# Attention on one core: the order of the query tiles in which the score maxima are taken

**Profile.** One profiled execution on the slowest core, in us unless ns is written; L12 is line 12 of the kernel. 1 busy time (PEld: TensorE's weight loads), 2 busy tenths in 40 slices (PEclk: granted clock), 3 DMA queues, 4 the chain that ended last, 5 costly groups with the idle time before them and its releaser, 6 DMA issues. The chain is left out here.

```text
span 1717.7 us, 35960 instructions
## 1 busy us (share of the span) xinstructions
PE 1464.0 (85%) x13008; PEld 881.4 (51%) x13008; DVE 1118.3 (65%) x2638; ACT 696.8 (41%) x942; POOL 437.3 (25%) x733
## 2 busy tenths in 40 slices
PE   4787799999999888579999989999977874597797
PEld 3444466665666544224434334343326772597697
DVE  3898355555555579578778777877818755455467
ACT  2221222222222145556656646656653432524314
POOL 1444100000000144422222222132223441707402
PEclk8899799999999899859999999999988986799899
DMA  3200000000000034431121121110013216311203
GB/s 110 58 1 1 1 1 0 0 0 0 0 0 0 21 107 151 137 60 27 20 40 20 21 35 26 20 29 12 2 34 114 88 42 164 68 50 52 51 4 52
DMA packets 91968, 69.47 MB, mean 40 GB/s; under 512 B 50080, under 2 KB 72480, under 8 KB 91552
## 3 DMA queue, kind: packets, MB, share of 16 engines
q1 hardware_dynamic: 91808, 67.34, 15.7%
HBM read 43.79 MB, written 23.13 MB: 39 GB/s over the span
## 5 line engine op out<-in xcount | busy, mean ns | idle before, releaser
L1265 DVE TENSOR_REDUCE MP<-PS 128x1 f32<-128x512 f32 (+3 forms) x768 | 383.7, 551 | 117.4 <-PE PS L1407 77.3
L1383 ACT ACTIVATE PT<-PS 128x1024 f32<-128x1024 f32 (+3 forms) x384 | 290.8, 811 | 166.5 <-PE PS L1453 165.8
L1403 PE MATMUL PS<-KS,QS 96*128 96x512 bf16 (+3 forms) x768 | 242.6, 350 | 27.5 <-DMA KS<-qk_parts 21.8
L1453 PE MATMUL PS<-QS,KS 99*128 99x512 bf16 (+3 forms) x768 | 193.2, 336 | 13.3 <-issue 6.8
L1348 POOL TENSOR_SCALAR_AFFINE_SELECT PT<-PT 128x256 f32<-128x256 f32 x256 | 102.5, 409 | 374.1 <-ACT PT L1383 372.5
L682 DVE TENSOR_TENSOR HH<-PS,SG 128x1024 f32<-128x1024 f32 x72 | 88.2, 1225 | 146.5 <-PE PS L776 135.6
L730 ACT ACTIVATE SG<-PS 128x1024 f32<-128x1024 f32 x72 | 73.0, 1023 | 254.7 <-PE PS L770 254.7
L1403 PEld LDWEIGHTS PS<-KS,QS 96*128 96x128 bf16 x768 | 71.6, 99 | 203.9 <-DVE MP L1265 109.8
L1430 PE MATMUL PS<-PT,VG 128*32 128x512 f32 (+3 forms) x1536 | 166.4, 506 | 5.7 <-POOL PT L1348 5.6
L759 PEld LDWEIGHTS PS<-WD,HH 128*128 128x128 f32 x1152 | 138.7, 192 | 30.6 <-issue 30.6
L776 PE MATMUL PS<-HT,WU 128*128 128x512 f32 x288 | 137.2, 599 | 10.8 <-DVE HH L682 10.8
(11 more groups left out here) (293 smaller groups left out, 2427.0 us busy)
## 6 DMA issues: line engine op xcount, KB each, us to landing
future_v<-VF SPq DMA_DIRECT2D x8, 1024.0 KB, 4.3
VF<-future_v SPq DMA_DIRECT2D x8, 1024.0 KB, 5.3
qk_parts<-PARTS SPq DMA_DIRECT2D x24, 256.0 KB, 2.6
QS<-qk_parts SPq DMA_DIRECT2D x96, 64.0 KB
KS<-qk_parts SPq DMA_DIRECT2D x96, 64.0 KB
XR<-ht_mid SPq DMA_DIRECT2D x8, 512.0 KB, 19.0
h<-H SPq DMA_DIRECT2D x8, 256.0 KB, 2.3
H<-h SPq DMA_DIRECT2D x8, 256.0 KB, 2.9
```

Source lines behind the costliest of these rows:

```text
L1265: nc.vector.reduce_max(c.MP[:, t, half, h:h + 1], c.PS[:, max_bank(u), 0:w], X_AXIS).then_inc(max_taken, 1)
L1383: nc.scalar.activation(c.PT[:, u % 2, p, :, 0:w], c.PS[:, 2 * p:2 * p + 2, 0:w], ACT.Exp).then_inc(exp_done, 1)
L1403: last = nc.tensor.matmul(c.PS[:, bank, 0:w], c.QS[0:KM, slot, h, t * P:(t + 1) * P], c.KS[0:KM, slot, h, 512 * half:512 * half + w], star ...
L1453: mm = nc.tensor.matmul(c.PS[:, h, 0:w], c.KS[0:KA, g, h, s * P:(s + 1) * P], c.QS[0:KA, g, h, first:first + w], start=True, stop=True)
```

**Old kernel.**

| what | value |
|---|---|
| time, median of 3 runs | 1714.48 us (1709.16 to 1715.92) |
| the profiled execution's own time / its span | 1719.38 us / 1717.7 us |
| busy over the span | PE 85%, DVE (VectorE) 65%, ACT 41%, POOL 25% |
| stretch of attention, 735 to 1245 us | PE 485.53 us busy of 510.00, DVE 400.66, ACT 299.90, POOL 126.58 |
| granted TensorE clock in that stretch | 0.95 of full speed |
| L1265, the 768 reductions | 383.7 us busy, 117.4 us idle before them |
| weight loads of L1403 waited for L1265 | 109.8 us in 230 waits |

**Computes.**

```python
attn = jnp.einsum('bhtd,bhsd->bhts', q, k) * hs ** (-0.5)
causal_mask = jnp.arange(T)[None, :] <= rows
full_attn = ...  # causal scores, and future scores in columns t+1 .. t+4
sm = jax.nn.softmax(full_attn, axis=-1)
causal_x = jnp.einsum('bhts,bhsd->bhtd', sm_causal, v)
new_x = (causal_x + future_x).transpose(0, 2, 1, 3).reshape(B, T, D)
```

**Modification.** The 12 pairs (t, half) are listed in an order of their own; each still has its 4 heads in a row. By columns the old order was 128, 256, 384, 512, 512, 128, 512, 256, 512, 384, 512, 512, and the new one is 512, 512, 512, 512, 128, 512, 512, 384, 384, 256, 256, 128. Nothing else is changed: LEAD, the four entries to a unit, the ring of banks and the waits are formed as before.

```diff
 HALVES, HB = 2, 4
 UNITS = [(half, s) for half in range(HALVES) for s in range(HB * (half + 1))]
 
-MAX_UNITS = [(t, half, h) for t in range(NC) for half in range(t // HB + 1) for h in range(GH)]
+MAX_TILES = ((3, 0), (4, 0), (5, 0), (6, 0), (4, 1), (7, 0), (7, 1), (6, 1), (2, 0), (1, 0), (5, 1), (0, 0))
+MAX_UNITS = [(t, half, h) for t, half in MAX_TILES for h in range(GH)]
```

**Outcome.** The edit cost 0.81% of the run time.

With the new order the kernel takes 1730.14 us (median of 8, 1726.26 to 1733.55) against 1715.39 us (median of 8, 1709.16 to 1723.44) before: a ratio of 1.0081, 95% interval 1.0063 to 1.0098. The change makes it slower by 0.8%. One run in the experiments, one of five of the kernel with 18 wide reductions, took 2209.91 us at a granted clock of 0.637, where the others had 0.917 to 0.931, and is left out of its ratio.

The account below looks back on a forecast made before the run. PE was taken to pace the attention loop, with VectorE the limit in units 9 to 3. Saving 6 us over 15 groups, less 2 to 3 for the lead, gave 4 us less: 1710 us, range 1696 to 1726.

Parts of the forecast that it names:

- Units 4 to 8 are PE's own and get 0.6 us shorter: Attention loop, units 4 to 8: five wide matmuls leave (1.1 us), eight diagonal ones come (0.45 us); 13.9 us becomes 13.3.
- In units 9 to 3 PE's gaps are filled and the stretch stays at 17.1 to 17.5 us: Attention loop, units 9 to 3: moved wide maxima fill PE's idle gaps; 17.1 to 17.5 us expected against 17.1.
- VectorE becomes the limit there: Units 9 to 3: 28 reductions take 15.7 us, VectorE some 17.2 in all, before about 14.6; PE needs about 16.
- The shift no longer waits behind wide reductions: Units 9 to 3: the shift is freed from waiting behind wide reductions, helping hold 17.1 to 17.5 us; no separate size.
- The lead costs 2 to 3 us: Before the loop: 14 maxima, paced by VectorE, become all wide, 8.7 us instead of 5.8, about 2 to 3 back.
- The sum, 4 us less: Whole kernel: about 0.4 us less a group, 6 us in 15 groups, less the lead's 2 to 3; 1710 us.
- The one way to be slower that was named: Narrow units: PE stalls on the three banks, 0.6 us more a group, about 1726 us; slower by over 0.5%: chance 0.21.

**Why the prediction was wrong.**

**The main cause.** The new order puts the narrow tile (4,1), 128 columns, where PE has to wait anyway. The second scores of unit 1 go to the PSUM banks that the second exponential of unit 0 reads, so from the first scores of unit 0 to them 2.7 us pass, for two exponentials of 1024 columns, one after the other. The values of unit 0 also need this exponential and the mask behind it, and start 3.35 us after the first scores, in either order. Up to the second scores PE takes five maxima and up to the values six. In the old order four of the six are of (4,0), 512 columns, and PE is nearly filled; in the new order four are of (4,1), and it waits more (0.34 us for the exponential at the second scores, 0.24 before). The wide matmuls that are not done under this wait are done later, at their full price. With only this exchange put into the old order, a group took 31.61 us instead of 31.03 and the kernel 1728.16 us, a ratio of 1.0074 (1.0051 to 1.0097) where the whole change has 1.0081. With (4,1) moved back behind (7,0) in the new order, a group took 31.02 and the kernel 1722.34. With the exponentials of unit 0 cut to half their columns the 2.7 us fell to 2.4, the 3.35 to 2.92 and the group to 31.12.

Of the 0.58 us that the exchange alone costs a group, about 0.4 is the lighter work under the wait: four maxima of 128 columns instead of 512, each about 0.1 us cheaper with the diagonal's second matmul counted (an estimate from spacings in the traces: 0.22 us from a wide maximum to what follows it, 1071.30 to 1071.52 in the kernel after, and 0.12 to 0.13 for a narrow one with its diagonal, 1067.64 to 1067.77 in the kernel before). The rest is as large as the wait of 0.19 us for a reduction that appears in unit 2; no run takes it out alone.

**Step by step.**

- *Units 4 to 8 are PE's own and get 0.6 us shorter.* Right: 13.95 us became 13.36. The count of columns and diagonal matmuls was enough for it.
- *In units 9 to 3 PE's gaps are filled and the stretch stays at 17.1 to 17.5 us.* This is the step that failed: the stretch took 18.20, from 17.08. The prediction took all gaps as room for any matmul, with a sum over seven units. In units 9 and 10 there was little gap to fill and the wide maxima came on top, 0.28 and 0.17 us (0.41 and 0.09 in the two orders with every reduction cut to half its columns, so most of it is PE's own time). The one gap that wide maxima can fill, in units 0 and 1, was filled before and was emptied by the change: units 0 to 2 took 7.19 us instead of 6.59. With (4,1) moved back behind (7,0) the stretch still took 17.67, a little over the stated 17.5.
- *VectorE becomes the limit there.* Wrong as the cause, though the profile looks like it: PE's weight loads waited 125 us for reductions instead of 110. With every reduction cut to half its columns the new order still took 13.3 us more than the old one (1711.86 against 1698.58 us). With 18 wide reductions in the stretch instead of 22, and nothing changed in units 0 to 2, the stretch gained 0.3 of the 1.1 us and a group 0.13.
- *The shift no longer waits behind wide reductions.* It no longer waits in unit 9, but there was less to win than one group shows. Where the maxima taken are those of the middle two batches, for which VectorE's code is a loop, unit 9 took 2.81 us before, with a wait of 0.52 us for the combined maxima; where they are those of the first or the last batch it took 2.47, with a wait of 0.18. After, unit 9 takes 3.09 in either. So a plain group costs 0.54 us more in the loop and 0.88 more outside it (30.69 to 31.57), and outside it 0.33 stays with (4,1) moved back (31.02). The prediction multiplied a group of the loop by 15.
- *The lead costs 2 to 3 us.* Right for the maxima, too much for the kernel: from the first maximum to the first scores 31.69 us became 32.64, 1 us. In the kernel before PE was done with the maxima 1.12 us early and waited for the DMA of the shift ahead of its first scores (766.71); in the kernel after it does not wait there, so the wider maxima cost 2 us and half of it fills this wait. TensorE runs at 1.2 GHz in this stretch (a granted clock of 0.5 from 718 to 773 us before).
- *The sum, 4 us less.* The 15 groups together took 498.2 us instead of 487.3, 10.8 more; with the lead this is 11.8 of the 14.75 us between the medians. The one way to be slower that was named, about 1726 us, is near in size (1730.14), but by PE's waits for the three banks, which is not what the runs showed; that it comes close is luck. The range ends 4 us short.

**What does not close.** With (4,1) moved back behind (7,0) the new order equals the old one in the loop, yet the kernel stays slower: 1722.34 us, 1.0051 (1.0027 to 1.0074). Its profile shows 3.0 us more in the 15 groups (0.33 us in each plain group outside the loop, the rest in groups at a batch's end) and 1 us more in the lead. More than this goes with the granted clock, which differs from run to run of one kernel: the kernel before took 1723.21 us at a mean granted clock of 0.918 and 1710.90 at 0.928. In the runs with 0.920 to 0.922 the medians are 1717.8 us for the kernel before (6 runs), 1720.8 for this one (4 runs) and 1728.9 for the kernel after (4 runs). So at a like clock 3.0 and 11.1 us are left, close to what the profiles show in lead and groups (4.1 and 11.8). Whether the order itself lowers the clock, or these runs happened to have less of it, remains open.

In the groups behind the end of a batch TensorE's clock falls. The stretches of the kernel before and after, with the granted clock as the last figure but two:

```profile
1029.00:1036.00 7.00, 6.34 (x20) 2.27 (x24) 3.63 (x6) 4.82 (x5) 1.23 (x3) 0.52 0.29 62
1036.00:1056.00 20.00, 19.74 (x150) 7.82 (x143) 16.32 (x36) 12.33 (x17) 2.85 (x7) 1.00 0.00 1
```

```profile
1034.00:1045.00 11.00, 8.88 (x34) 3.24 (x34) 3.69 (x9) 5.24 (x6) 1.63 (x4) 0.53 0.22 48
1045.00:1055.00 10.00, 9.99 (x84) 4.62 (x83) 8.72 (x18) 5.88 (x10) 1.58 (x4) 1.00 0.01 2
```

PE had stood idle for 3.8 and 3.5 us before it. In the kernel before, the first scores behind the batch's end, two matmuls of 512 columns, take 1.03 us, where those of a plain group take 0.60 (1063.29):

```profile
1029.66 1.03 PE L1453 MATMUL PS<-QS,KS 99*128 99x512 bf16 x2 [3.76 <-issue]
```

The three groups behind a batch's end take 9.9 us more than plain ones of the loop before and 12.5 after. This is 2.6 us of the 10.8; one profile of each kernel stands behind it, so it may be chance.

**How the Trainium skill reads here.** The Trainium skill, "TensorE: Matmul & The Clock Gate", section "Step-by-step: what each phase is for", says that matmuls stay in program order and only weight loads are pulled ahead. The trace of the kernel after agrees: the second scores of unit 1 wait for the exponential until 1073.57, and no matmul behind them starts before (the next maximum at 1073.91, the values of unit 0 at 1074.22). That is why the order of entries matters at all: work behind a waiting matmul can't slip in. The Trainium skill, "ScalarE: Activation LUTs", section "What ACT_TABLE_LOAD costs", gives 186 ns and 0.833 ns for each element where scale and bias are immediates, by its figures an estimate of 1.04 us for 1024 elements. The trace of the kernel after agrees, with a mean of 1026 ns over 180 of them. By this mean two of them are about 2 us of the 2.7 us span.

**What to carry to other kernels.**

Filling an engine that works in order is a matter of place, not of sums: find the spans of fixed length in which it waits for another engine's chain, and put the longest independent work there; a sum over several stages hides that one of them is full and the next has a hole. When most waits name one engine, halve that engine's work in both versions before it is blamed: if the difference between them stays, the waits only show where time was lost, not why. Read steady stages from groups of every kind (looped, unrolled, behind a loop's end) before a saving is multiplied.

**What the runs showed of the hardware.**

The same instructions in the same order repeat to about 0.01 us from group to group, so a single trace decides on differences of 0.1 us in a unit.

In the kernel before, the combining of the maxima is slower in the looped batches than in the others. VectorE's MG operation, GpSimd's mask on the exponentials and the transpose of PE that waits for MG, outside the loop and in it:

```profile
822.87 0.21 DVE L1282 TENSOR_TENSOR MG<-MX,FMAX 128x32 f32<-128x32 f32 x1
822.91 0.42 POOL L1348 TENSOR_SCALAR_AFFINE_SELECT PT<-PT 128x256 f32<-128x256 f32 x1 [0.51 <-ACT PT L1383]
823.13 0.09 PEld L1413 LDWEIGHTS PS<-IDENT,MG 128*32 128x32 f32 x1 [0.18 <-DVE MG L1282]
```

```profile
1085.97 0.19 DVE L1282 TENSOR_TENSOR SHIFT<-MX,FMAX 128x32 f32 x1 [0.15 <-DVE MX L1278]
1086.00 0.44 POOL L1348 TENSOR_SCALAR_AFFINE_SELECT PT<-PT 128x256 f32<-128x256 f32 x1 [0.51 <-ACT PT L1383]
1086.08 0.42 DVE L1282 TENSOR_TENSOR MG<-MX,FMAX 128x32 f32<-128x32 f32 x1
1086.55 0.09 PEld L1413 LDWEIGHTS PS<-IDENT,MG 128*32 128x32 f32 x1 [0.52 <-DVE MG L1282]
```

The two differ by 0.21 us in the operation and 0.34 in the wait. The loop is not the reason for the longer operation: in the kernel after it is the other way round, MG takes 0.42 us outside the loop (the first group aside) and 0.20 in it, where SHIFT takes 0.37 instead. What decides is whether the mask is already under way on GpSimd when VectorE's operation starts:

```profile
824.14 0.41 POOL L1349 TENSOR_SCALAR_AFFINE_SELECT PT<-PT 128x256 f32<-128x256 f32 x1 [12.95 <-ACT PT L1384]
824.20 0.42 DVE L1283 TENSOR_TENSOR MG<-MX,FMAX 128x32 f32<-128x32 f32 x1
```

Each group has three such operations of VectorE with two inputs (MX, SHIFT, MG), 384 in the eight traces. 84 of them take 0.36 to 0.45 us; all 84 start while a mask is under way and end 0.04 to 0.07 us behind it. The 245 that start with no mask under way take 0.19 to 0.22. The other 55 start near a mask's end: 40 with less than 0.04 us of it left take 0.20, and 15 with 0.23 us left take 0.27. So the operation seems to wait for the mask to end; what the two engines share is not shown here.

What does go with the loop is the idle time between MX and SHIFT: 0.15 to 0.17 us in each group of the loop and 0.03 outside it, in all eight kernels. In the loop the addresses that SHIFT reads and writes depend on the loop's counter, outside it they do not; that this is the reason was not tried. In the kernel before, these 0.12 us are enough to move MG behind the start of the mask, and the two together are unit 9's extra 0.34 us.
